# Whole slots for x, a shorter ring for s, stores in nine pieces and loads from ScalarE in a gated grid convolution

## Chip, cores and metric

The kernel runs on one core of one Trainium2 chip. The metric is the device time of the kernel in microseconds (us). PE is TensorE (PEld its weight loads), DVE VectorE, ACT ScalarE, POOL GpSimd, SP SyncE; SPq is the DMA queue that SP issues on.

## The reference

The input is 32 images of 128 channels with 96 x 96 pixels, float32. Each image is group-normalized, gated per channel, sent through a graph convolution in which a pixel sums its own, its upper and its left neighbour, and added to itself.

```python
xn = group_norm(x)                       # 32 groups of 4 channels
y = mean(xn, (2, 3))
y = sigmoid(relu(y @ fc1.T) @ fc2.T)     # one gate per image and channel
xw = (xn * y) @ gcn_w                    # over channels
agg = segment_sum(xw[src] * norm, dst)   # edges: down, right, self
out = x + agg + gcn_b
```

The weight of an edge is the product of the inverse square roots of the degrees of its ends: 1/3 inside the grid, more at the first row and column.

## The kernel before

Channels lie on the 128 partitions; an image is 9216 pixels on the free axis, in three thirds of 3072 (`TPIX`, 32 rows). Normalization, gate and 1/3 are folded into the 128 x 128 weights, so the big work of an image is: build s = x + up + left on DVE, mix s by PE with `w_scaled`, add x and a bias, store. The weights of an image need the statistics of all of it, so two images overlap: while the chunks of image t are mixed and taken, the sums, the squares and s of image t + 1 are made.

**Storage.** x lies in a ring of eleven thirds (`RING`, `x_ring`). Where an image wraps inside, its row before is copied (`copy_row`, L281) and POOL splits two instructions (`runs`). s has two buffers of a whole image, six thirds. The output overwrites x in place and is stored from there, one third at a time.

**SP** issues everything: image 0, the six parameters, then the loads as far as the ring goes, then in turn a store, two loads, two stores, a load. A load waits for the store of the third that it overwrites.

**Chunks.** An image has nine chunks of 1024 pixels in the order `ORDER`, in three slots of two PSUM banks each (chunk q in slot q % 3). A SEEDED chunk has x copied into PSUM by ACT first (`seed`, L326) and is taken by ACT (`take`, L332); an ADDED chunk is taken by DVE, which adds x (L523); the MIXED chunks, at the places 2, 5 and 8, are those of third 2, whose s is only up + left; matmuls with `w_plus_eye` (weights plus the identity, L672) add x both ways, and ACT takes them. The float32 matmul of 512 columns shows as two records. An ordinary chunk has four records, a MIXED one eight: 48 an image. The order of work on each engine is written out by hand in the loops over t.

**The turn of an image** is the chain from statistics to weights: `mix_stats` (PE, L633) sends sums and squares through the group matrix; ACT `take_moments` (L287, L290); DVE `take_dev` and `take_var` (L531, L540); ACT `guess_rstd` (Ln, Exp: L295, L297); DVE `refine_rstd` (L546 to L554); PE `mix_hidden` (L639); ACT `take_hidden` (L301); PE `mix_gate` (L644); ACT `exp_gate` (L305); DVE `scale_gate` (L558 to L566, `w_plus_eye` last); ACT `scale_weights` (L311, `w_scaled`); PE `mix_bias` (L649); ACT `take_bias` (L316). PE's part is put behind chunks by the table `after`:

```python
after[(7, 0)] = [lambda: mix_stats(t + 1)]
after[(7, 1)] = [lambda: mix_shift(t + 2)]
after[(8, 1)] = [lambda: mix_hidden(t + 1), lambda: mix_gate(t + 1), lambda: mix_bias(t + 1)]
```

The pair is the chunk's place and its half: (8, 1) is behind the last matmul of the image.

**Other work.** ACT squares x in six pieces per image (`square`, L266), each of which needs a shift from the first row (`mix_shift`, L621, which needs the group matrix `mean_mix`). DVE adds up (`add_up`, L497, thirds 0 and 1), adds left (`add_left`, L508), makes up + left at once for third 2 (`add_up_and_left`, L516) and sums two rows (L480). POOL corrects the first rows and columns of s (`edges_of_x`, `edges_of_mean`, `fix_top`, `fix_middle`, `fix_bottom_left`, `fix_bottom_right`, L408 to L462).

## Time and profile before

| | |
|---|---|
| median of 3 runs | 826.65 us (826.15 to 827.42) |
| profiled execution, own time | 827.75 us |
| profiled execution, span | 826.0 us |
| busy PE, DVE, ACT, POOL | 729.9, 709.6, 665.0, 388.0 us |
| HBM read, written | 151.32 MB, 150.99 MB |

The span reaches from the first to the last instruction of one profiled execution; its own time has the start and the end of the program around it. Busy time is the time in which an engine executes something; waiting isn't in it. A release is told as the engine that a waiting one waited for.

### The profile page before, as it was taken

The page shows a single profiled execution, that of the slowest core. Times are in us where ns is not written, and L with a number is a line of the kernel's source. Part 1 is how long each engine was busy: PE and PEld are TensorE (multiplying, and loading weights), DVE is VectorE, ACT ScalarE, POOL GpSimd, SP SyncE. Part 2 cuts the span into 40 slices and gives each one's busy share as a digit, 9 for nine tenths or more (in the row PEclk, how much of TensorE's full clock was granted, in tenths as well). Part 3 has the DMA queues.
Part 4 walks back from the last instruction along what each step waited for, and adds up shares of the span by engine and source line. Part 5 has one row for each costly group of instructions (what it writes and reads, how often), then busy time and mean ns, then how long its engine had stood idle before and what let it go on. Part 6 is the DMA issues. An engine that isn't in the chain of part 4 may idle for free.

```text
span 826.0 us, 7899 instructions
## 1 busy us (share of the span) xinstructions
PE 729.9 (88%) x1860; PEld 336.4 (41%) x1860; DVE 709.6 (86%) x832; ACT 665.0 (81%) x1031; POOL 388.0 (47%) x529
## 2 busy tenths in 40 slices
PE   1399999999999999999999999999999999999996
PEld 0244444444444444444444444444444444444442
DVE  5478999999899999989999998999999889999871
ACT  2788888889788888878888987888888788898763
POOL 3324554455454445455445545445545534545520
PEclk9999999999999999999999999999999999999998
DMA  9938999999899999989999998999999999999355
GB/s 359 430 161 334 401 391 402 390 389 382 351 400 405 392 381 386 384 365 407 384 392 381 388 383 364 407 387 389 382 387 402 392 367 382 388 378 392 154 229 229
DMA packets 28556, 302.82 MB, mean 367 GB/s; under 512 B 3296, under 2 KB 3936, under 8 KB 3936
## 3 DMA queue, kind: packets, MB, share of 16 engines
q1 hardware_dynamic: 28512, 302.33, 90.3%
q8 instruction: 16, 0.26, 0.1%
q14 instruction: 28, 0.23, 0.1%
HBM read 151.32 MB, written 150.99 MB: 366 GB/s over the span
## 4 chain that ended last, share of the span: by engine, by line
PE 78%; issue 9%; ACT 8%; DMA 3%; DVE 2%; SPq 0%; DVEq 0%; ACTq 0%
PE ps L669 52%; PE ps L672 20%; ACT junk L266 4%; DMA x_ring<-in_x 3%; ACT w_scaled L311 2%; PE ps_gate L644 2%; PE ps_gate L649 2%; PE ps_mean L633 1%; ACT hidden L301 1%; ACT expz L305 1%; DVE gate L560 1%; DVE scale L562 1%; DVE expz L558 1%; PE ps_gate L639 1%; PE ps_gate L621 0%
## 5 line engine op out<-in xcount | busy, mean ns | idle before, releaser
L669 PE MATMUL ps<-s_buf,w_scaled 128*128 128x512 f32 x1152 | 554.5, 610 | 0.0
L669 PEld LDWEIGHTS ps<-s_buf,w_scaled 128*128 128x128 f32 x1152 | 216.0, 194 | 238.7 <-issue 238.7
L266 ACT ACTIVATE junk<-x_ring,shift 128x1536 bf16<-128x1536 f32 x192 | 300.7, 1566 | 3.1
L332 ACT ACTIVATE x_ring<-ps,bias 128x1024 f32<-128x1024 f32 x192 | 212.4, 1106 | 61.5 <-PE ps L672 58.6
L508 DVE TENSOR_TENSOR s_buf<-s_buf,x_ring 128x1425 f32<-128x1425 f32 (+2 forms) x96 | 214.2, 2231 | 0.2 <-issue 0.2
L497 DVE SCALAR_TENSOR_TENSOR s_buf<-x_ring 128x2976 f32<-128x2976 f32 x64 | 213.5, 3336 | 0.3 <-DMA x_ring<-in_x 0.3
L672 PE MATMUL ps<-x_ring,w_plus_eye 128*128 128x512 f32 x384 | 196.1, 592 | 0.0
L451 POOL TENSOR_TENSOR s_buf<-s_buf,edge 128x64 f32<-128x64 f32 x32 | 101.7, 3178 | 156.7 <-DVE s_buf L508 156.7
L523 DVE SCALAR_TENSOR_TENSOR x_ring<-ps,bias,x_ring 128x1024 f32<-128x1024 f32 x96 | 123.1, 1282 | 24.7 <-PE ps L669 24.6
L672 PEld LDWEIGHTS ps<-x_ring,w_plus_eye 128*128 128x128 f32 x384 | 73.0, 190 | 91.8 <-issue 91.8
L516 DVE SCALAR_TENSOR_TENSOR s_buf<-x_ring 128x3072 f32<-128x3072 f32 x32 | 107.2, 3349 | 0.3 <-DMA x_ring<-in_x 0.3
L326 ACT ACTIVATE ps<-x_ring 128x1024 f32<-128x1024 f32 x96 | 98.0, 1021 | 6.4 <-ACT x_ring L332 0.7
L414 POOL TENSOR_TENSOR top<-row 128x95 f32<-128x95 f32 x32 | 95.2, 2974 | 0.0
L457 POOL COPY s_buf<-edge 128x32 f32<-128x32 f32 x32 | 9.2, 289 | 144.2 <-DVE s_buf L516 144.1
L462 POOL TENSOR_TENSOR s_buf<-s_buf,edge 128x32 f32<-128x32 f32 x32 | 55.1, 1722 | 2.7
L429 POOL TENSOR_SCALAR edge<-x_ring,moments 128x95 f32<-128x95 f32 (+4 forms) x38 | 15.0, 399 | 84.4 <-ACT means_junk L287 84.4
L649 PE MATMUL ps_gate<-moments,w_scaled 128*128 128x1 f32 x64 | 12.4, 264 | 40.8 <-ACT w_scaled L311 40.8
L531 DVE TENSOR_SCALAR_CACHE_REDUCE dev_junk<-stats,moments 128x6 f32<-128x6 f32 x32 | 7.0, 220 | 36.7 <-ACT means_junk L287 36.7
L266 ACT ACTIVATION_READ_ACCUMULATOR junk<-x_ring,shift 128x1 f32 x192 | 36.2, 189 | 0.0
L633 PE MATMUL ps_mean<-stats,mean_mix 128*128 128x13 f32 x64 | 11.8, 259 | 19.2 <-ACT junk L266 19.2
L311 ACT ACTIVATE w_scaled<-gcn_w,scale 128x128 f32<-128x128 f32 x32 | 12.8, 402 | 19.7 <-DVE scale L562 19.7
L633 PEld LDWEIGHTS ps_mean<-stats,mean_mix 128*128 128x128 f32 x64 | 9.7, 191 | 45.5 <-issue 45.5
(51 smaller groups left out, 355.3 us busy)
## 6 DMA issues: line engine op xcount, KB each, us to landing
x_ring<-in_x SPq DMA_DIRECT2D x96, 1536.0 KB, 11.0
out<-x_ring SPq DMA_DIRECT2D x96, 1536.0 KB, 6.1
fc<-in_fc SPq DMA_DIRECT2D x2, 64.0 KB, 11.0
mean_mix<-in_mean_mix SPq DMA_DIRECT2D x1, 64.0 KB, 12.1
gcn_w<-in_gcn_w SPq DMA_DIRECT2D x1, 64.0 KB, 11.7
eye<-in_eye SPq DMA_DIRECT2D x1, 64.0 KB, 11.4
gcn_b<-in_gcn_b SPq DMA_DIRECT2D x1, 0.5 KB, 12.0
```

The source lines that it names most:

```text
L266: nc.scalar.activation(junk[:, :], x_third(t, h // 2, h % 2 * HPIX, HPIX), ACT.Square, bias=of(shift, t), accum_out=stat(t, SQUARES + h)). ...
L326: nc.scalar.activation(ps_chunk(q), x_chunk(t, q), ACT.Identity).then_inc(seeded, 1)
L332: nc.scalar.activation(x_chunk(t, q), ps_chunk(q), ACT.Identity, bias=of(bias, t)).then_inc(act_took, 1)
L414: nc.gpsimd.tensor_tensor(r[:, 0, 1:W], row_15[:, 1:W], row_15[:, 0:W - 1], ALU.add).then_inc(edge_steps, 1)
L451: nc.gpsimd.tensor_tensor(s[:, :, 0:2], s[:, :, 0:2], edge[t % 2][:, TROWS:2 * TROWS, :], ALU.add).then_inc(s_ready[1], 1)
L462: nc.gpsimd.tensor_tensor(cells, cells, edge[t % 2][:, 2 * TROWS:H, 1], ALU.add).then_inc(s_ready[2], 1)
L497: nc.vector.scalar_tensor_tensor(out=s_flat(t, j * TPIX + skip, n), in0=x_third(t, j, skip, n), scalar=1.0, in1=x_third(t, j, skip - W, n) ...
L508: nc.vector.tensor_tensor(cells, cells, x_rows(t, j, row, n)[:, :, 0:W - 1], ALU.add).then_inc(lefts_added, 1)
L516: nc.vector.scalar_tensor_tensor(out=s_flat(t, 2 * TPIX, TPIX), in0=x_third(t, 2, -W, TPIX), scalar=1.0, in1=x_third(t, 2, -1, TPIX), op0= ...
L523: nc.vector.scalar_tensor_tensor(out=x_chunk(t, q), in0=ps_chunk(q), scalar=of(bias, t), in1=x_chunk(t, q), op0=ALU.add, op1=ALU.add).then ...
L669: last = nc.tensor.matmul(bank, w_scaled[t % 2][:, :], s_flat(t, pixel, BANK), start=kind != SEEDED, stop=kind != MIXED, skip_group_check= ...
L672: last = nc.tensor.matmul(bank, w_plus_eye[t % 2][:, :], x_third(t, j, k % THIRDS * CPIX + b * BANK, BANK), start=False, stop=True)
```

## The change

- x lies in four whole slots (twelve thirds), each slot and third with a semaphore of its own; no row copies, no split instructions. s lies in a ring of five thirds.
- ACT issues the parameters at the start (`mean_mix` first) and each later load (`load`), which waits for the stores of the image four before. SP issues the first four images, the first third in two halves, and then only stores: nine an image, one per chunk, in the order 0, 1, 2, 3, 5, 4, 6, 7, 8.
- PE: `mix_stats` behind (6, 0), `mix_hidden` behind (7, 1), `mix_gate` behind (8, 0), `mix_bias` behind (8, 1), `mix_shift` behind (5, 1).
- New orders on ACT and DVE; the two row sums are one instruction in three images of four; `refine_rstd` has one instruction less; `take_ends` moves from ACT to POOL; `fix_bottom_right` moves behind `fix_top`.
- The last image has its chunks in natural order and its MIXED chunks taken as ADDED; for them DVE adds x into the last third of s (`add_x_in_last`). Its `scale_gate` leaves out `w_plus_eye`.

```diff
 
-    RING = 11
+    SLOTS = 4
+    S_THIRDS = 5
     THIRDS = 3
...
+    ROW_0, T0, T1, T2, ENDS, ROW_95, SQUARES = range(7)
     SUMS = SQUARES
     EPS_COLUMN = SQUARES + HALVES
     STATS = EPS_COLUMN + 1
 
-    def act_takes(t, q):
-
-        return t * 6 + sum(p % KINDS != ADDED for p in range(q + 1))
-
-    def dve_takes(t, q):
-        return t * 3 + sum(p % KINDS == ADDED for p in range(q + 1))
+    def order(t):
+        return range(CHUNKS) if t == LAST else (0, 1, 6, 2, 3, 7, 4, 5, 8)
+
+    def kind(t, q):
+        return ADDED if t == LAST and q % KINDS == MIXED else q % KINDS
+
+    def taken(t, q, by_dve):
+
+        return (t * (CHUNKS // KINDS) * (1 if by_dve else 2)
+                + sum((kind(t, p) == ADDED) == by_dve for p in range(q + 1)))
 
     ctx = ExitStack()
...
+            at = t % SLOTS * PIX + j * TPIX + first
+            return x_slots[:, at:at + n]
...
+        def wait_x(engine, t, j):
+            engine.wait_ge(x_in[t % SLOTS][j], 16 * (t // SLOTS + 1))
+
+        def s_third(t, j, first, n):
+            at = (t * THIRDS + j) % S_THIRDS * TPIX + first
+            return s_ring[:, at:at + n]
...
-                    before, third = divmod(n - RING, THIRDS)
-                    sp.wait_ge(out_stored[third], 16 * (before + 1))
-                sp.dma_start(x_third(t, j, 0, TPIX),
-                             x_dram[t, :, j * TPIX:(j + 1) * TPIX]).then_inc(x_in[j], 16)
-
+                    sp.wait_ge(out_stored[j], 16 * PER_THIRD * t)
+                at = order(t)[q] * CPIX
+                sp.dma_start(out_dram[t, :, at:at + CPIX], x_chunk(t, q)).then_inc(out_stored[j], 16)
+
+            for t in range(IMAGES):
+                for q in (0, 1, 2, 3, 5, 4, 6, 7, 8):
+                    store(t, q)
             for j in range(THIRDS):
-                load(0, j)
-            for dst, src in ((mean_mix, mean_mix_dram), (gcn_w, gcn_w_dram), (eye, eye_dram),
-                             (fc1, fc1_dram), (fc2, fc2_dram), (gcn_b, gcn_b_dram)):
-                sp.dma_start(dst[:, :], src).then_inc(params_in, 16)
-            def store(t, j):
-                sp.wait_ge(act_took, act_takes(t, (3, 6, 8)[j]))
-                if j != 2:
-                    sp.wait_ge(dve_took, dve_takes(t, (1, 7)[j]))
-                if t:
-                    sp.wait_ge(out_stored[j], 16 * t)
-                sp.dma_start(out_dram[t, :, j * TPIX:(j + 1) * TPIX],
-                              x_third(t, j, 0, TPIX)).then_inc(out_stored[j], 16)
-
-            loads = ((n // THIRDS, n % THIRDS) for n in range(THIRDS, IMAGES * THIRDS))
-
-            def load_next(count):
-                for t, j in islice(loads, count):
-                    load(t, j)
-
-            load_next(RING - THIRDS)
-            for t in range(IMAGES):
-                store(t, 0)
-                if t:
-                    load_next(2)
-                store(t, 1)
-                store(t, 2)
-                load_next(1)
-            for j in range(THIRDS):
-                sp.wait_ge(out_stored[j], 16 * IMAGES)
+                sp.wait_ge(out_stored[j], 16 * PER_THIRD * IMAGES)
 
         @block.scalar
         def _(act):
-            nc.scalar.preload_act_table_set("natural_log_exp_and_others")
-
             def take_shift(t):
 
                 act.wait_ge(shift_mixed, t + 1)
...
+            def load(t, j):
+                act.wait_ge(out_stored[j], 16 * PER_THIRD * (t - SLOTS + 1))
+                act.dma_start(x_third(t, j, 0, TPIX),
+                              x_dram[t, :, j * TPIX:(j + 1) * TPIX]).then_inc(x_in[t % SLOTS][j], 16)
+
+            act.dma_start(mean_mix[:, :], mean_mix_dram).then_inc(mean_mix_in, 16)
+            for dst, src in ((fc1, fc1_dram), (fc2, fc2_dram), (gcn_w, gcn_w_dram), (gcn_b, gcn_b_dram), (eye, eye_dram)):
+                act.dma_start(dst[:, :], src).then_inc(params_in, 16)
+            nc.scalar.preload_act_table_set("natural_log_exp_and_others")
...
-            for h in range(HALVES - 1):
+            for h in range(HALVES):
                 square(0, h)
-            take_ends(0)
-            square(0, HALVES - 1)
             take_moments(0)
+            take_shift(1)
             guess_rstd(0)
             seed(0, 0)
             take_hidden(0)
             exp_gate(0)
+            square(1, 0)
+            act.wait_ge(params_in, N_PARAMS)
             scale_weights(0)
+            square(1, 1)
             take_bias(0)
-            take_shift(1)
-            square(1, 0)
             for t in range(IMAGES):
                 soon, later = t + 1 < IMAGES, t + 2 < IMAGES
                 if soon:
-                    copy_rows(t + 1)
-                    square(t + 1, 1)
-                take(t, 0)
-                seed(t, 3)
-                if soon:
+                    take(t, 0)
+                    seed(t, 3)
                     square(t + 1, 2)
-                take(t, 2)
-                if soon:
                     square(t + 1, 3)
-                take(t, 3)
-                seed(t, 6)
-                if soon:
-                    take_ends(t + 1)
+                    take(t, 2)
+                    take(t, 3)
+                    seed(t, 6)
                     square(t + 1, 4)
-                take(t, 5)
-                if soon:
+                    if t and t + 3 < IMAGES:
+                        load(t + 3, 1)
                     square(t + 1, 5)
-                take(t, 6)
-                if soon:
+                    if t and t + 3 < IMAGES:
+                        load(t + 3, 2)
+                    take(t, 5)
                     take_moments(t + 1)
+                    if later:
+                        take_shift(t + 2)
+                    guess_rstd(t + 1)
+                    take(t, 6)
+                    take_hidden(t + 1)
                     seed(t + 1, 0)
-                    guess_rstd(t + 1)
-                if later:
-                    take_shift(t + 2)
-                    square(t + 2, 0)
-                if soon:
-                    take_hidden(t + 1)
                     exp_gate(t + 1)
+                    if later:
+                        square(t + 2, 0)
+                    if t + 4 < IMAGES:
+                        load(t + 4, 0)
                     scale_weights(t + 1)
-                take(t, 8)
-                if soon:
+                    take(t, 8)
+                    if later:
+                        square(t + 2, 1)
                     take_bias(t + 1)
+                else:
+                    take(t, 0)
+                    seed(t, 3)
+                    take(t, 3)
+                    seed(t, 6)
+                    take(t, 6)
 
         @block.gpsimd
         def _(pool):
...
                     fix_middle(t)
                 if t + 1 < IMAGES:
+                    ends(t + 1)
                     edges_of_x(t + 1)
                     fix_bottom_left(t + 1)
                     edges_of_mean(t + 1)
                     fix_top(t + 1)
+                    fix_bottom_right(t + 1)
...
-                dve.wait_ge(x_in[j - 1], 16 * (t + 1))
-                if wraps_after(t, j - 1):
-                    dve.wait_ge(row_copied, rows_copied(t, j - 1))
+            def sum_first_row(t):
+                if t == 0:
+                    dve.wait_ge(first_rows_in, 16)
+                else:
+                    wait_x(dve, t, 0)
+                nc.vector.reduce_sum(stat(t, ROW_0), x_third(t, 0, 0, W),
+                                     axis=mybir.AxisListType.X).then_inc(rows_summed, 1)
+
+            def sum_last_row(t):
+                wait_x(dve, t, 2)
+                nc.vector.reduce_sum(stat(t, ROW_95), x_third(t, 2, TPIX - W, W),
+                                     axis=mybir.AxisListType.X).then_inc(rows_summed, 1)
+
+            def sum_rows(t):
+
+                if t % SLOTS == SLOTS - 1 or t == LAST:
+                    sum_last_row(t)
+                    if t < LAST:
+                        sum_first_row(t + 1)
...
-                    dve.wait_ge(rest_summed, 3 * t + 1)
-                cells = s_rows(t, j * TROWS + row, n)[:, :, 1:W]
-                nc.vector.tensor_tensor(cells, cells, x_rows(t, j, row, n)[:, :, 0:W - 1], ALU.add).then_inc(lefts_added, 1)
+                    dve.wait_ge(rest_summed, 2 * t + 1)
+                cells = s_rows(t, j, row, n)[:, :, 1:W]
+                nc.vector.tensor_tensor(cells, cells, x_rows(t, j * TROWS + row, n)[:, :, 0:W - 1],
+                                        ALU.add).then_inc(lefts_added, 1)
 
             def add_up_and_left(t):
 
-                wait_row_before(t, 2)
-                dve.wait_ge(x_in[2], 16 * (t + 1))
-                if t >= 2:
-                    dve.wait_ge(chunk_mixed, (t - 1) * CHUNKS)
-                nc.vector.scalar_tensor_tensor(out=s_flat(t, 2 * TPIX, TPIX), in0=x_third(t, 2, -W, TPIX), scalar=1.0,
+                wait_x(dve, t, 1)
+                wait_x(dve, t, 2)
+                if t:
+                    dve.wait_ge(chunk_mixed, (t - 1) * CHUNKS + 4)
+                nc.vector.scalar_tensor_tensor(out=s_third(t, 2, 0, TPIX), in0=x_third(t, 2, -W, TPIX), scalar=1.0,
                                                in1=x_third(t, 2, -1, TPIX), op0=ALU.mult, op1=ALU.add,
                                                accum_out=stat(t, T2)).then_inc(rest_summed, 1)
+
+            def add_x_in_last():
+
+                dve.wait_ge(s_ready[2], S_STEPS[2] * IMAGES)
+                s = s_third(LAST, 2, 0, TPIX)
+                nc.vector.tensor_tensor(s, s, x_third(LAST, 2, 0, TPIX), ALU.add).then_inc(last_added, 1)
 
             def take(t, q):
                 dve.wait_ge(chunk_mixed, t * CHUNKS + q + 1)
...
                 nc.vector.tensor_scalar(of(newton, t), of(vgg, t), 0.5 / 3.0, 0.5, ALU.mult, ALU.add).then_inc(rstd_steps, 1)
-                dve.wait_ge(rstd_steps, t * 3 + 2)
-                nc.vector.tensor_tensor(of(rstd_3, t), of(guess, t), of(newton, t), ALU.mult).then_inc(rstd_steps, 1)
-                dve.wait_ge(rstd_steps, t * 3 + 3)
+                dve.wait_ge(rstd_steps, t * 2 + 2)
                 dve.wait_ge(dev_ready, t + 1)
-                nc.vector.tensor_tensor(of(pooled, t), of(rstd_3, t), of(dev, t), ALU.mult).then_inc(pooled_ready, 1)
+                nc.vector.scalar_tensor_tensor(out=of(pooled, t), in0=of(guess, t), scalar=of(newton, t), in1=of(dev, t),
+                                               op0=ALU.mult, op1=ALU.mult).then_inc(pooled_ready, 1)
 
             def scale_gate(t):
                 dve.wait_ge(expz_ready, t + 1)
...
                 take(t, 1)
-                if soon:
-                    add_up(t + 1, 1)
+                add_up(t + 1, 1)
+                add_up_and_left(t + 1)
                 take(t, 4)
-                if soon:
-                    add_up_and_left(t + 1)
-                    sum_row(t + 1, H - 1)
-                if later:
-                    sum_row(t + 2, 0)
-                if soon:
-                    start_top(t + 1)
-                    take_dev(t + 1)
-                    take_var(t + 1)
-                    end_top(t + 1)
-                    refine_rstd(t + 1)
+                take_var(t + 1)
+                take_dev(t + 1)
+                refine_rstd(t + 1)
+                end_top(t + 1)
                 take(t, 7)
-                if soon:
-                    scale_gate(t + 1)
-                    add_left(t + 1, 1, 0, TROWS)
+                scale_gate(t + 1)
+                add_left(t + 1, 1, 0, TROWS)
+            add_x_in_last()
+            for q in range(CHUNKS):
+                if kind(LAST, q) == ADDED:
+                    take(LAST, q)
 
         @block.tensor
         def _(pe):
             def mix_shift(t):
-                pe.wait_ge(row_0_summed, t + 1)
+                pe.wait_ge(rows_summed, 2 * t + 1)
                 if t >= 2:
                     pe.wait_ge(bias_ready, t - 1)
...
-                        f()
-
-            pe.wait_ge(params_in, N_PARAMS)
+                    if (q, b) in after:
+                        after[q, b]()
+
+            pe.wait_ge(mean_mix_in, 16)
             mix_shift(0)
+            pe.wait_ge(first_rows_in, 16)
             for b in range(BANKS):
                 opened = nc.tensor.matmul(ps_chunk(0)[:, b * BANK:(b + 1) * BANK], mean_mix[:, :],
                                           x_third(0, 0, b * BANK, BANK), start=True, stop=True)
             opened.then_inc(seeded, 1)
             mix_stats(0)
+            mix_shift(1)
+            pe.wait_ge(params_in, N_PARAMS)
             mix_hidden(0)
             mix_gate(0)
             mix_bias(0)
-            pe.wait_ge(bias_ready, 1)
-            mix_shift(1)
-
             for t in range(IMAGES):
                 after = {}
-                if t + 1 < IMAGES:
-                    after[(7, 0)] = [lambda: mix_stats(t + 1)]
-                    if t + 2 < IMAGES:
-                        after[(7, 1)] = [lambda: mix_shift(t + 2)]
-                    after[(8, 1)] = [lambda: mix_hidden(t + 1), lambda: mix_gate(t + 1), lambda: mix_bias(t + 1)]
+                if t < LAST:
+                    after[6, 0] = lambda: mix_stats(t + 1)
+                    after[7, 1] = lambda: mix_hidden(t + 1)
+                    after[8, 0] = lambda: mix_gate(t + 1)
+                    after[8, 1] = lambda: mix_bias(t + 1)
+                if t + 2 < IMAGES:
+                    after[5, 1] = lambda: mix_shift(t + 2)
                 for q in range(CHUNKS):
                     mix_chunk(t, q, after)
 
```

## Rows read from the trace of the kernel before

**Rows 1.** The page: one engine line of part 1, the chain by engine.
```profile
PE 729.9 (88%) x1860; PEld 336.4 (41%) x1860; DVE 709.6 (86%) x832; ACT 665.0 (81%) x1031; POOL 388.0 (47%) x529
...
PE 78%; issue 9%; ACT 8%; DMA 3%; DVE 2%; SPq 0%; DVEq 0%; ACTq 0%
```

**Rows 2.** Windows, a period: length, busy PE, PEld, DVE, ACT, POOL, clock, DMA share, GB/s.
```profile
393.00:417.19 24.19, 22.27 (x59) 10.30 (x58) 22.14 (x27) 20.65 (x33) 12.18 (x16) 1.00 0.97 391
```

**Rows 3.** Waits, 400.00 to 424.19: who waited for whom, us in total, times, longest.
```profile
ACT hidden L301 <- PE ps_gate L639: 0.8, 1, 0.8
...
DVE expz L558 <- ACT expz L305: 0.8, 1, 0.8
...
ACT w_scaled L311 <- DVE scale L562: 0.6, 1, 0.6
...
PE ps_gate L649 <- ACT w_scaled L311: 1.3, 1, 1.3
```

**Rows 4.** Timeline, PE behind two turns: start, duration, engine, line, operation.
```profile
209.23 6.23 PE L669 MATMUL ps<-s_buf,w_scaled 128*128 128x512 f32 x10
...
406.14 4.54 PE L669 MATMUL ps<-s_buf,w_scaled 128*128 128x512 f32 x10
```

**Rows 5.** Windows around the longer turn at 209, columns as in rows 2.
```profile
208.00:209.00 1.00, 0.01 (x1) 0.01 (x1) 0.90 (x5) 0.47 (x2) 0.00 (x0) 1.00 1.13 459
...
211.00:213.50 2.50, 2.50 (x4) 0.99 (x3) 2.50 (x2) 2.33 (x4) 1.30 (x1) 0.50 0.99 423
```

**Rows 6.** Timeline, the start and the end of the span.
```profile
14.30 3.36 DVE L516 SCALAR_TENSOR_TENSOR s_buf<-x_ring 128x3072 f32<-128x3072 f32 x1 [0.28 <-DMA x_ring<-in_x]
...
28.41 0.57 PE L633 MATMUL ps_mean<-stats,mean_mix 128*128 128x13 f32 x2 [7.40 <-ACT junk L266]
...
34.15 0.15 DVE L558 TENSOR_SCALAR expz<-expz 128x1 f32<-128x1 f32 x1 [1.64 <-ACT expz L305]
...
796.75 0.15 DVE L558 TENSOR_SCALAR expz<-expz 128x1 f32<-128x1 f32 x1 [0.58 <-ACT expz L305]
...
818.91 1.11 ACT L332 ACTIVATE x_ring<-ps,bias 128x1024 f32<-128x1024 f32 x1 [4.04 <-PE ps L672]
```

**Rows 7.** Timeline, DVE's large instructions in one period.
```profile
405.71 3.32 DVE L508 TENSOR_TENSOR s_buf<-s_buf,x_ring 128x3040 f32<-128x3040 f32 x1
...
408.94 3.25 DVE L497 SCALAR_TENSOR_TENSOR s_buf<-x_ring 128x2976 f32<-128x2976 f32 x1
...
412.12 1.28 DVE L523 SCALAR_TENSOR_TENSOR x_ring<-ps,bias,x_ring 128x1024 f32<-128x1024 f32 x1
...
417.92 3.35 DVE L516 SCALAR_TENSOR_TENSOR s_buf<-x_ring 128x3072 f32<-128x3072 f32 x1
```

**Rows 8.** Timeline, ACT behind `mix_stats`.
```profile
423.72 0.17 ACT L287 ACTIVATE means_junk<-ps_mean 128x6 f32<-128x6 f32 x1
...
424.02 0.29 ACT L290 ACTIVATE offset_sq<-shift,moments 128x1 f32<-128x1 f32 x1
```

**Rows 9.** Timeline, SP's DMA issues: start, time of issuing.
```profile
416.99 0.33 SPq L230 DMA_DIRECT2D out<-x_ring  x1
...
417.41 1.35 SPq L216 DMA_DIRECT2D x_ring<-in_x  x2
```

**Rows 10.** DMA issues by line: count, KB each, median us from issue to landing.
```profile
x_ring<-in_x SPq DMA_DIRECT2D x96, 1536.0 KB, 11.0
...
out<-x_ring SPq DMA_DIRECT2D x96, 1536.0 KB, 6.1
```

**Rows 11.** Windows for the DMA rate, columns as in rows 2.
```profile
13.00:17.00 4.00, 0.20 (x1) 0.20 (x2) 3.72 (x3) 0.00 (x0) 2.59 (x1) 1.00 0.92 325
...
18.00:44.00 26.00, 13.22 (x28) 6.44 (x27) 13.59 (x20) 19.66 (x32) 11.58 (x21) 1.00 1.01 430
...
402.00:412.00 10.00, 8.46 (x25) 4.22 (x24) 8.99 (x12) 8.02 (x12) 4.82 (x8) 1.00 1.01 429
...
412.00:413.00 1.00, 1.00 (x3) 0.38 (x2) 1.00 (x3) 0.27 (x2) 0.91 (x3) 1.00 0.96 295
```

230 lines of the change are left out of this document (106 added, 124 removed).

## Prediction

> **What bounds the kernel now.** I read the page first: busy shares, the slices, the chain [rows 1]. PE is busy 88%, DVE 86%, ACT 81%, and 78% of the chain is PE. Such shares can't choose between engines this close, so I cut out one steady image, one period of 24.19 us [rows 2]: PE 22.27 busy, DVE 22.14, ACT 20.65, DMA share 0.97 at 391 GB/s. An image moves 9.44 MB (six transfers of 1.57 MB).
>
> Then the waits inside one period [rows 3]: ACT for `mix_hidden` 0.8, DVE for ACT's exp 0.8, ACT for DVE's scale 0.6, PE for `w_scaled` 1.3. These are the links of one serial turn between two images (`mix_hidden`, `mix_gate`, `scale_gate`, `scale_weights`, `mix_bias`), and the next image's matmuls start only behind it. That turn is the bound: PE idles in it, the others wait inside it. The 48 big matmul records of an image step by 0.43 (ten take 4.5 with the last one's drain [rows 4]): 20.6 us; the rest of the 24.19 is turn and small matmuls.
>
> Six of the 32 images are longer by 1.7 us: ten matmuls take 6.23 instead of 4.54 behind the turn [rows 4], and the granted clock reads 0.50, the 1.2 GHz level, after PE had been idle for nearly all of the microsecond from 208 [rows 5]. That, too, belongs to the turn.
>
> Last the two ends. DVE's `scale_gate` of image 0 starts at 34.15, that of image 31 at 796.75, the span ends at 826.0 [rows 6]. So: 34.15 + 31 periods (762.6, 24.6 each) + 29.25.
>
> **The change, part by part.** All times from one `scale_gate` (DVE) to the next.
>
> *The turn.* `mix_stats` moves from behind the first half of chunk 7 to behind that of chunk 6; `mix_hidden` and `mix_gate` go between the halves of chunks 7 and 8, so PE streams while the others answer. The DVE order, by the durations and the steps between starts of [rows 7] (start to start an instruction takes up to 0.1 less than its duration): `scale_gate` 0.9, left add 3.2, up add 3.2, row sums 0.3, half a left add 1.6, take 1.2, up add 3.4, third add 3.3: 17.1. `mix_stats` needs the third add, so it starts at 17.2. Take 4 ends at 18.4. The moments come some 0.4 and the offset 0.7 behind `mix_stats` (these two steps are 0.30 apart [rows 8]; the 0.4 is my estimate from ACT's free start), `take_var` right after take 4; ahead of Ln and Exp there is no seed any more: guess at 19.0. Refining is one instruction shorter: 0.7, to 19.75. The second half of the left add 1.65, take 7 1.2: 22.6. Meanwhile PE: chunk 7 starts when take 4 frees its banks, 18.5, to 20.2; `mix_hidden`; half of chunk 8, 1.72, `mix_gate` at 22.0; exp comes out at 22.65. Both paths end together: a period of 22.7, 22.8 with some issue time. So the turn is worth 1.4 us an image and DVE becomes the tightest engine: it can hardly go below the 22.14 it is busy now.
>
> *The clock.* PE now waits in small pieces (about 0.4 at `mix_stats`, 0.2 at chunk 7, 1 at the bias). I expect the six 1.7 us dips to go, and keep 1.7 for a slow start.
>
> *Loads on ACT.* ACT is busy 20.65 of a period [rows 2], some 21.0 with the small gaps between instructions, and the new order keeps that (square behind square costs 0.2 more twice; the ends go to POOL, 0.28). Added are three DMA issues. The trace has none on ACT; on SP a store takes 0.33, and two loads behind it 1.35, so up to about 0.8 for one [rows 9]. At 0.34 each ACT needs 22.0 and its square 5 still ends before 17.2: nothing. Below zero it can't go. At 0.82, two of them stand ahead of `take_moments`, which then comes at 19.2 instead of 17.7: a period of 24.3. I take the small value, as an engine already working on a square can cover its sequencer. Each load also waits for stores of the image four before; everything of ACT is queued behind. The takes in question end 12 to 15 us earlier, and a store lands in a median 6.1 us [rows 10], so the wait is nothing while stores land within 12.
>
> *Ring sizes.* Twelve thirds of x instead of eleven: ample. s falls from six thirds to five: the third add now needs chunk 3 of the same image mixed, at about 10.7 plus, and starts at 13.8. Covered by 3 us; if chunk 3 came later than that, DVE would be late one for one. POOL's right edge moves behind `fix_top`, ready 1.7 into the next period; chunk 2 wants it at 5.5. The row copies and POOL's split instructions vanish, off the path.
>
> *Output in nine pieces, two queues.* Here is the bound from below. Loads alone ran at 430 GB/s for 26 us, stores alone (those issued at 404) at 429 [rows 11]: 9.44 MB then take 21.95. In the mixed period the engines were busy 0.97 of 24.19, 23.46: 1.5 lost, and one row shows where: 295 GB/s in the microsecond in which the stores give way to a load. Whether two queues lose that is not in the trace: 0 or 1.5. Small packets: from 13 to 17 us six small transfers pass, and 325 instead of 430 is 0.98 us lost. The change adds six transfers an image, of larger packets: 0 to 0.98. So 21.95 to 24.4; I take the middle, 23.2, since the trace has neither packets of 4 KB nor two queues. That is longer than the 22.8 of the compute: DMA becomes the bound while loads run, 28 periods; the last three load nothing and take 22.8.
>
> The six small transfers show a cost by count. The Trainium skill ("DMA: Bandwidth & Descriptors", section Bandwidth) goes further: batch transfers to 1 MiB or more, with 341 GB/s measured at 1 MB; the pieces here are 0.5 MB. An estimate by that page of the Trainium skill, stores at 341 and loads at 430, is 24.8 us an image and a total of about 811. The trace agrees for a lone transfer and not for a queue: the last store needs 6.0 us to the end of the span where 430 GB/s would need 3.7, yet queued ones run at 430 [rows 6, 11].
>
> *Start.* Now `mean_mix` is queued behind all of image 0, the six squares wait for it, and `mix_stats` comes at 28.41, though the last third of x had landed when its add began at 14.30 [rows 6]. After: `mean_mix` is issued at once, half of the first third can be squared from about 6, and the squares end soon after the last third. The parameters beside it push that from 14.3 to 15.2. The third add 3.4 and a row sum: `mix_stats` at 19.0, 9.4 earlier. The rest takes 5.2 (5.7 now): `scale_gate` at 24.2.
>
> *End.* After `scale_gate` the last image: left add 3.2 to 3.9; adding x to its last third 3.3, to 7.2; six takes by DVE, the last bound by PE, which has 36 records instead of 48: last take at 18.6. The last store has 0.5 MB instead of 1.57, 2.4 us less than the 6.0 now: 22.1 instead of 29.25.
>
> **Sum.** 24.2 + 28 x 23.2 + 3 x 22.8 + 22.1 + 1.7 = 766.0, against the profiled span of 826.0. Its own time was 827.75 and the median of the runs 826.65; I add the median's 0.65 above the span: 767. The saving is 60: 10 at the start, 7 at the end, 43 in the periods.
>
> **Rivals.**
>
> A. Two queues run at full rate: the compute's 22.8 holds everywhere. For it: 430 in both pure directions; against: DVE must then idle only 0.7 a period. 24.2 + 31 x 22.8 + 22.1 + 1.7 + 0.65 = 755.5. Chance 0.23.
>
> B. Issuing loads costs ACT 0.82 each, or a load waits there: 24.3 a period, 802. For it: the 0.84 rows; against: those stood behind stores on SP. Chance 0.10.
>
> C. The pieces and the mixing cost their full bound, 24.4: 24.2 + 28 x 24.4 + 68.4 + 24.5 = 800. For it: the 295 row; against: it lasts a microsecond. Chance 0.10.
>
> F. Each piece has a cost of its own that a full queue doesn't hide: stores pass at the 325 GB/s of the window with small transfers, 14.5 us an image, loads at 430, 11.0: 25.5 and a total of 24.2 + 714 + 68.4 + 24.5 = 831, slower than before. Against: those transfers have rows of 512 bytes or less, the pieces 4 KB. Chance 0.03. (The 1 MiB rule of the Trainium skill, "DMA: Bandwidth & Descriptors", section Bandwidth, would put this case at 811.)
>
> D. Slower: a loop through the stores. ACT waits at a load for stores that land late, meanwhile takes nothing, so the next stores are later. It decides from a landing time of 12 us on; each microsecond past that is one a period. The whole is slower than before from a period of 25.1 (24.2 + 31 x 25.1 + 24.5 = 827); a landing at 14.5 us gives 25.3, and 833. For it: loads now take a median 11.0 to land in a shared queue [rows 10]; against: stores go in a queue of their own. Chance 0.03.
>
> E. The turn does not get shorter, another wait takes its place: the period stays 24.2, so 24.2 + 750 + 24.5 = 799; only the ends gain. For it: DVE is busy 22.14 already. Chance 0.06.
>
> **How the numbers follow.** The forecast has 0.45: its own range, the DMA period between 22.9 and 23.7, is 758 to 781. With A wholly and B, C and E at 799 to 802 the range goes to 748 to 803. A measurement of this kernel tells 0.2% from no change. Slower are D and F less the strip about no change: 0.05 and 0.01; faster 0.94.
>
> **What the profile after would show.** First the steady period: 23.2 with DMA share at 1 if DMA bounds, and waits of ACT or DVE for x (`x_slots<-in_x`); with a share below 0.97 and 22.8 it is A. PE's wait for `w_scaled` should fall from 1.27 to about 1, without the waits between; PEclk without 0.5. B shows as ACT idle or DMA rows of 0.8 on ACT's queue ahead of `take_moments`; D as ACT waiting for `out`. `mix_stats` of image 0 at 19, `scale_gate` at 24, the end 22 behind the last `scale_gate`. The forecast is wrong if the period is under 22.5 or over 23.9: then a DVE step is shorter than its row, or the DMA rate of mixed queues isn't between 387 and 430.

## Result: 803.0 us, 2.8% faster, where 767 was predicted

The changed kernel takes 803.04 us (median of 4 runs, 800.58 to 806.34), against 826.65 before: a ratio of 0.9716 [0.9678 to 0.9754]. It is faster, as forecast, but by 23.6 us where the sum said 60, and just above the range of 748 to 803.

The page of the changed kernel first: its span, the engine line, the chain by engine (compare [rows 1]) and the DMA issues (line, engine, count, KB each, median us from issue to landing; compare [rows 10]). The profiled execution's own time was 800.58.

```profile
span 798.4 us, 8294 instructions
...
PE 731.0 (92%) x1848; PEld 329.3 (41%) x1848; DVE 710.5 (89%) x780; ACT 657.4 (82%) x990; POOL 364.5 (46%) x549
...
PE 52%; DMA 32%; ACT 8%; issue 4%; DVE 2%; ACTq 1%; SPq 0%; DVEq 0%
...
out<-x_slots SPq DMA_DIRECT2D x288, 512.0 KB, 9.1
x_slots<-in_x ACTq DMA_DIRECT2D x84, 1536.0 KB, 9.6
```

The chain went from 3% DMA to 32%. That reads like the forecast "DMA becomes the bound", but the next view says otherwise. These are windows of the changed kernel, columns as in [rows 2]: three periods, 4 us within the second, and 500 us of the steady part.

```profile
128.55:151.19 22.64, 22.32 (x59) 9.99 (x58) 21.97 (x25) 20.41 (x32) 12.14 (x18) 1.00 1.02 395
246.56:275.50 28.94, 24.90 (x59) 11.36 (x58) 21.97 (x24) 20.83 (x32) 8.68 (x17) 0.88 0.91 355
252.00:256.00 4.00, 3.81 (x6) 1.94 (x7) 3.78 (x4) 2.84 (x5) 3.91 (x4) 0.50 1.06 423
395.86:418.50 22.64, 22.32 (x59) 9.98 (x58) 21.97 (x25) 20.43 (x32) 12.14 (x18) 1.00 0.99 384
418.50:443.64 25.14, 22.13 (x60) 10.02 (x59) 21.89 (x24) 20.71 (x32) 11.83 (x17) 1.00 1.01 395
100.00:600.00 500.00, 466.80 (x1181) 209.93 (x1182) 451.12 (x497) 420.93 (x633) 230.74 (x349) 0.97 0.99 389
```

A DMA bound in every period should make all of them alike. Instead there are two kinds: 18 of the 31 periods take 22.60 to 22.70 us, 13 take 24.1 to 28.9. The mean is 24.21, from image 0's `scale_gate` at 25.61 to image 31's at 776.05: 750.44 over 31. The long ones add 750.4 - 31 x 22.65 = 48 us, 2.2 of it in the first period, which belongs to the start (it is 24.0 to 31.1 in every run below that computes).

What the long ones wait for stands in the waits of the changed kernel (who, for whom, us in total, times, longest), first of the compute engines, then of SP.

```profile
ACT w_scaled L285 <- DMA out<-x_slots: 30.5, 12, 3.6
...
PE ps_gate L651 <- ACT w_scaled L285: 43.4, 31, 4.0
```

```profile
SPq L227 <- DMA out<-x_slots: 55.8, 30, 4.0
```

ACT stands 12 times before `scale_weights` until a store has landed, once in each long period but the first. L285 is that activation; the wait belongs to `load(t + 4, 0)`, which is issued just ahead of it and waits for the stores of the same third of image t. The timeline of the changed kernel shows such a turn (start, duration, engine, line, operation, idle time before it and its releaser):

```profile
246.36 0.17 ACT L279 ACTIVATE expz<-ps_gate 128x1 f32<-128x1 f32 x1 [0.84 <-PE ps_gate L646]
...
251.29 0.33 ACTq L308 DMA_DIRECT2D x_slots<-in_x  x1
251.73 0.40 ACT L285 ACTIVATE w_scaled<-gcn_w,scale 128x128 f32<-128x128 f32 x1 [3.62 <-DMA out<-x_slots]
...
252.19 0.59 PE L651 MATMUL ps_gate<-moments,w_scaled 128*128 128x1 f32 x2 [4.04 <-ACT w_scaled L285]
252.64 7.21 PE L670 MATMUL ps<-s_ring,w_scaled 128*128 128x512 f32 x10
```

The load is issued at 251.29, the weights follow 0.44 later, and PE has been idle for 4.04. Then its clock is at 0.50, the 1.2 GHz level (window 252 to 256 above), and the next ten large matmuls, which took 4.54 in [rows 4], take 7.21. That explains the period: 22.65 + 3.62 of waiting + 2.67 for the clock = 28.94. The period from 418.50 had 2.58 of waiting and an idle PE for 3.01, its clock stayed at 1.00, and it takes 25.14: 22.65 + 2.5. Over all 12, the waits are 30.5 us and the matmuls behind nine of them take 17.0 longer than 4.54 each; together that is the loss to within 2 us. The length of the pause alone does not decide on the clock: behind an idle PE of 1.82 us in the turn at 373 the matmuls took 6.23.

Why the store was so late I read from the turn with the smaller wait, 418.50. The timeline of the changed kernel has ACT's takes of places 2 and 3 in one row, and SP's issues of the two stores in single rows; chunks 0, 1 and 2 of an image, its first third, are at places 0, 1 and 3, so `load(t + 4, 0)` needs the store of place 3.

```profile
405.97 2.10 ACT L304 ACTIVATE x_slots<-ps,bias 128x1024 f32<-128x1024 f32 x2
...
409.10 0.33 SPq L229 DMA_DIRECT2D out<-x_slots  x1
```

Take 2 ends at 407.0, take 3 at 408.1, yet SP issues the store of place 2 only at 409.10 and that of place 3 behind it. What SP waited for is L227, its own wait in `store`: before a piece goes out, all three pieces of that third of the image before must have landed. For place 2 (chunk 6, third 2) the last of these is place 8 of the image before, issued at 398.71, whose landing time the line view of that store gives as:

```profile
DMA to landing us min/median/max: 10.3/10.3/10.3
```

398.71 + 10.3 = 409.0: SP was held until there, and with it the store of place 3, which had no reason of its own to wait. The chain of waits of the changed kernel goes on from it (start, duration, what):

```profile
409.53 12.65 DMA out<-x_slots
422.18 0.02 issue
422.20 0.34 ACTq L308
...
422.64 0.41 ACT w_scaled L285
```

The square ahead of the load starts at 418.39 and covers it: in the undisturbed turn at 395.72 the load was issued 0.05 behind the start of that square. So ACT was ready to issue it at 418.4, 10.4 us behind the end of take 3, and a landing by 419.6 (422.20 less the 2.58 for which the engine stood idle) would have cost nothing. These 11.5 us I call the room of the load. SP had spent 1.4 of them, and the landing took 12.65: 409.53 + 12.65 = 422.18. Two landing times stand in a row, joined by the order of SP's queue.

### The profile page after: what moved, and what is told of

Same layout as the page of the kernel before. It is cut to its first block, busy times and chain, and to the rows that moved or that the text cites. A ratio compares the mean times of both kernels' runs of the same rounds, so it can differ in the third digit from the quotient of the medians.

```text
span 798.4 us, 8294 instructions
## 1 busy us (share of the span) xinstructions
PE 731.0 (92%) x1848; PEld 329.3 (41%) x1848; DVE 710.5 (89%) x780; ACT 657.4 (82%) x990; POOL 364.5 (46%) x549
## 4 chain that ended last, share of the span: by engine, by line
PE 52%; DMA 32%; ACT 8%; issue 4%; DVE 2%; ACTq 1%; SPq 0%; DVEq 0%
PE ps L670 39%; DMA out<-x_slots 30%; PE ps L673 10%; ACT junk L254 3%; ACT x_slots L304 3%; DMA eye<-in_eye 2%; PE ps_gate L651 1%; ACT w_scaled L285 1%; DVE s_ring L504 1%; PE ps_mean L635 1%; ACTq L308 1%; DVE x_slots L526 0%; DVE s_ring L513 0%; DVE s_ring L493 0%; PE ps_gate L646 0%
## 5 line engine op out<-in xcount | busy, mean ns | idle before, releaser
L670 PE MATMUL ps<-s_ring,w_scaled 128*128 128x512 f32 x1152 | 569.8, 624 | 0.4 <-issue 0.4
L254 ACT ACTIVATE junk<-x_slots,shift 128x1536 bf16<-128x1536 f32 x192 | 301.1, 1568 | 8.2 <-DMA x_slots<-in_x 1.8
L670 PEld LDWEIGHTS ps<-s_ring,w_scaled 128*128 128x128 f32 x1152 | 212.6, 197 | 219.2 <-issue 218.1
L304 ACT ACTIVATE x_slots<-ps,bias 128x1024 f32<-128x1024 f32 x189 | 205.9, 1100 | 28.9 <-PE ps L670 24.0
L504 DVE TENSOR_TENSOR s_ring<-s_ring,x_slots 128x1425 f32<-128x1425 f32 (+2 forms) x96 | 214.1, 2230 | 0.0
L493 DVE SCALAR_TENSOR_TENSOR s_ring<-x_slots 128x2976 f32<-128x2976 f32 x64 | 211.2, 3300 | 2.5 <-DMA x_slots<-in_x 2.5
L673 PE MATMUL ps<-x_slots,w_plus_eye 128*128 128x512 f32 x372 | 190.0, 592 | 0.0
L430 POOL TENSOR_TENSOR s_ring<-s_ring,edge 128x64 f32<-128x64 f32 x32 | 104.7, 3273 | 135.4 <-DVE s_ring L504 135.4
L526 DVE SCALAR_TENSOR_TENSOR x_slots<-ps,bias,x_slots 128x1024 f32<-128x1024 f32 x99 | 126.4, 1277 | 17.6 <-PE ps L670 17.6
L513 DVE SCALAR_TENSOR_TENSOR s_ring<-x_slots 128x3072 f32<-128x3072 f32 x32 | 109.2, 3411 | 6.8 <-PE ps L670 6.2
L285 ACT ACTIVATE w_scaled<-gcn_w,scale 128x128 f32<-128x128 f32 x32 | 12.6, 393 | 31.2 <-DMA out<-x_slots 30.5
## 6 DMA issues: line engine op xcount, KB each, us to landing
eye<-in_eye ACTq DMA_DIRECT2D x1, 64.0 KB, 19.9
```

Of the source, the lines that this page charges most:

```text
L254: nc.scalar.activation(junk[:, :], x_third(t, 0, h * HPIX, HPIX), ACT.Square, bias=of(shift, t), accum_out=stat(t, SQUARES + h)).then_inc( ...
L304: nc.scalar.activation(x_chunk(t, q), ps_chunk(q), ACT.Identity, bias=of(bias, t)).then_inc(act_took, 1)
L430: nc.gpsimd.tensor_tensor(s[:, :, 0:2], s[:, :, 0:2], edge[t % 2][:, TROWS:2 * TROWS, :], ALU.add).then_inc(s_ready[1], 1)
L493: nc.vector.scalar_tensor_tensor(out=s_third(t, j, skip, n), in0=x_third(t, j, skip, n), scalar=1.0, in1=x_third(t, j, skip - W, n), op0=A ...
L504: nc.vector.tensor_tensor(cells, cells, x_rows(t, j * TROWS + row, n)[:, :, 0:W - 1], ALU.add).then_inc(lefts_added, 1)
L513: nc.vector.scalar_tensor_tensor(out=s_third(t, 2, 0, TPIX), in0=x_third(t, 2, -W, TPIX), scalar=1.0, in1=x_third(t, 2, -1, TPIX), op0=ALU ...
```

## Two explanations, and the runs that tell them apart

**T, DMA time.** The first reading of the result: the DMA engines are full. Their share is 0.99, the chain is 32% DMA, and the 24.2 of the mean period is what the packets need; the waits are only where fullness shows. Then moving a wait does nothing, and the kernel stays near 800.

**W, the wait.** DMA has room. The loss comes from the place of `load(t + 4, 0)`: it waits for a store issued half a period earlier and has the whole turn queued behind it. Put where it finds the stores landed, the kernel gives the compute period of 22.65 throughout, and about 755.

In all diffs below "-" is the changed kernel. All ratios are to the kernel before, from runs beside it.

**The load later.** The load of the first third moves from the turn into the next image's squares: it is then issued 19.0 us behind the end of take 3 (398.30 against 379.3), where ACT was ready for it after 10.4. The room, up to the landing that would delay ACT's next take, grows from 11.5 to 20.1.

```diff
@@ body of the loop over t, ACT
                     square(t + 1, 3)
+                    if t and t + 3 < IMAGES:
+                        load(t + 3, 0)
...
                         square(t + 2, 0)
-                    if t + 4 < IMAGES:
-                        load(t + 4, 0)
                     scale_weights(t + 1)
```

> The changed kernel with ACT's load of the first third (the one that ACT waited up to 3.6 us for) issued 9 us later, in the next period behind square 3. Theory T, the DMA engines are full (24.0 us of packets an image): the waits for stores go, the period becomes an even 24.0 to 24.2, the time 792 to 798. Rival W, DMA would keep up and the wait itself is the loss: a period of 22.65 throughout and 757 to 762.

Measured: 754.57 us, ratio 0.9121 [0.9108 to 0.9135], 8.8% faster than before and 6% faster than the changed kernel, 2.4 us below the range of W. T falls. The same windows, now of this kernel:

```profile
395.86:418.50 22.64, 22.32 (x60) 9.98 (x59) 21.96 (x25) 20.49 (x32) 11.99 (x18) 1.00 1.02 417
100.00:600.00 500.00, 492.74 (x1281) 220.13 (x1280) 484.70 (x534) 452.27 (x684) 265.31 (x375) 1.00 1.02 417
```

Every period but the first (24.25) is 22.60 to 22.83, and the same engines move 417 GB/s where the changed kernel had 389, at a share that rose only from 0.99 to 1.02. The stores take even longer to land, and SP waits for them longer, but nothing of the turn stands behind either:

```profile
SPq L227 <- DMA out<-x_slots: 91.4, 58, 3.4
...
out<-x_slots SPq DMA_DIRECT2D x288, 512.0 KB, 11.0
```

**Whole thirds as stores, load where it was.** Three stores of 1.5 MB an image instead of nine pieces.

```diff
-                for q in (0, 1, 2, 3, 5, 4, 6, 7, 8):
-                    store(t, q)
+                for j in range(THIRDS):
+                    store(t, j)
```

Here `store` waits for all takes of the third.

> The changed kernel with three stores of a whole third (1.57 MB) an image instead of nine pieces. T with a cost of pieces (a packet of 4096 bytes takes 159 ns, one of 12288 takes 460, so 0.4 us an image): DMA needs 23.5, but the stores land later and ACT waits for them more often: 788 to 802. Pieces cost nothing: only the later landing is left, 805 to 820. W expects the same 805 to 820.

Measured: 762.54 us, 0.9211 [0.9196 to 0.9226]. Both theories missed; I had counted only that the store starts later. What I had overlooked is the second link: with one store a third SP's wait for the image before comes a whole period after that store and never blocks (SP has no wait for `out` left but that at the end). In the waits of this kernel ACT's is nearly gone, though a store takes a median 11.5 us to land (besides, 2.4 us before a take, in four images):

```profile
ACT w_scaled L285 <- DMA out<-x_slots: 1.3, 1, 1.3
```

**Both edits.**

> Both edits: whole-third stores and the first third's load issued later. T with a cost of pieces: a period of 23.4 to 23.6, 775 to 782. T without: 24.0, 792 to 798, like the late load alone. W: 757 to 762.

Measured: 757.97 us, 0.9157 [0.9142 to 0.9173]. Within the range of W; behind a first period of 25.20 all are 22.60 to 22.82. It is 3.4 us behind the late load with pieces, of which the end has 2.5: the last store is 1.5 MB, and the span ends 24.9 behind the last `scale_gate` instead of 22.3. That is what the nine pieces are worth.

**Half the bytes of the loads.** ACT's loads bring only the first half of each third, so the rest of x is stale from image 4 on.

```diff
-                act.dma_start(x_third(t, j, 0, TPIX),
-                              x_dram[t, :, j * TPIX:(j + 1) * TPIX])...
+                act.dma_start(x_third(t, j, 0, TPIX // 2),
+                              x_dram[t, :, j * TPIX:j * TPIX + TPIX // 2])...
```

> The changed kernel, in which each load by ACT brings only the first half of its third (the other half of the slot keeps old data, so the output from image 4 on is not the reference's); a quarter of the DMA bytes is gone, all waits and instructions stay. T and W both expect the compute's own period, 22.65, from end to end, without waits for stores and without the slower clock: 24.9 + 31 x 22.65 + 22.4 + 2 = 752 to 760. If it stays above 775, something other than DMA makes the long periods.

Measured: 759.47 us, 0.9175 [0.916 to 0.919]. Stores now land in a median 4.2 us, and the waits go without moving anything, but for one early 2.8. So the loss hangs on landing time under load, and W's two remedies (an early landing, a late wait) give the same period, 22.64. Fewer bytes don't make it shorter, so 22.64 is compute.

**The changed kernel once more,** in another series of runs, to see that it is not these runs that differ.

> The changed kernel as it is, beside the others of this call, since moving one load gave 754.6 and the packets of that run were faster too (loads 476 ns a packet on average, 500 in the changed kernel's profile). Theory L, the wait of ACT for late stores makes the long periods: 798 to 806 again. Rival M, the DMA engines were slower in the first measurement for a reason outside the kernel: near 755 to 765 now, with few waits for stores.

Measured: 804.0 us, 0.9737 [0.9698 to 0.9775]; ACT waits 11 times, 29.5 us in all. The effect repeats.

**The load behind `take_bias`.** A place between the two: behind the turn, but ahead of the next image's first take.

```diff
-                    if t + 4 < IMAGES:
-                        load(t + 4, 0)
                     scale_weights(t + 1)
...
                     take_bias(t + 1)
+                    if t + 4 < IMAGES:
+                        load(t + 4, 0)
```

> The first third's load is issued at the end of the same iteration, behind w_scaled, take 8, a square and the bias: some 3 us later than in the changed kernel, 6 us earlier than in the late variant. Theory L: the stores have landed or the wait is short and w_scaled no longer stands behind it: 754 to 765. If the price were the DMA engines' rate, as the changed kernel: within 1% of it.

Measured: 775.19 us, 0.937 [0.9348 to 0.9393], so my 754 to 765 missed by 10. The waits of this kernel:

```profile
ACT x_slots L304 <- DMA out<-x_slots: 19.4, 19, 1.2
...
SPq L227 <- DMA out<-x_slots: 178.2, 58, 4.8
```

The room is 14.2 us behind the end of take 3 (391.1 to 405.3 in one such period), and the landing is late by 1 us, in 19 images instead of 12. From the third to the 29th all periods take 22.9 to 23.9, none of them 22.65. The first take stands behind the wait, and PE's `mix_stats` waits 18.0 us in all for ACT's squares. So 2.7 us more room (14.2 against 11.5) were worth 29 us, and 5.9 more (20.1, the late load) another 21.

**What DMA alone can do.** No computation at all: x goes in and straight out, `out` being x itself. First loads on ACT's queue and pieces on SP's:

> All compute left out: x goes in and out unchanged, loads of a third by ACT, stores in pieces of 0.5 MB by SP, as deep as the four slots allow (the output is x). It measures the DMA engines' period by itself: 22.0 to 22.5 an image, 705 to 725, if mixed queues cost nothing but the pieces; 23.9 and 765 to 775 by the sum of losses of the first explanation (1.5 for mixing, 0.4 for pieces).

then whole thirds, load and store in turn, all on SP's queue:

> All compute left out, loads and stores of whole thirds alternating in SP's one queue, eight loads ahead, as the kernel before issued them: 21.95 an image, 703 to 715, if changing direction costs nothing; 23.5 and 750 to 760 if the 1.5 us an image of the kernel before belongs to one queue that changes direction.

Measured: 722.74 and 711.26 us. The windows of the two:

```profile
100.00:600.00 500.00, 0.00 (x0) 1.00 1.02 422
```

```profile
100.00:600.00 500.00, 0.00 (x0) 1.00 1.01 430
```

9.44 MB at 430 GB/s are 21.95 us, at 422 22.35. So alternating reads and writes in one queue costs nothing against the pure directions of [rows 11], and two queues with pieces cost 0.4 together. The 24.2 us of packets that T saw in the changed kernel can't all have been work, then: a share of 0.99 went with 389 GB/s there, of 1.02 with 417 under the late load, of 1.01 with 430 here.

**SP's semaphores apart.** One semaphore for each slot and third, so that SP waits only for image t-4 and never blocks; the load stays where the change put it.

```diff
-                if t:
-                    sp.wait_ge(out_stored[j], 16 * PER_THIRD * t)
+                if t >= SLOTS:
+                    sp.wait_ge(out_stored[t % SLOTS][j], 16 * PER_THIRD * (t // SLOTS))
```

> The changed kernel with a store semaphore for each slot and third, so that SP no longer waits, before the first store of a third, for the stores of that third of the image just before (up to 4 us in the changed kernel, with the store of place 3 queued behind it). If that is a link of the loop: the store of place 3 is issued at once, 1.4 us earlier in the period looked at, ACT waits less and in fewer periods: 775 to 798. If only ACT's wait counts and the landing is set by the DMA queues alone: 800 to 806, as before.

Measured: 768.18 us, 0.9281 [0.9234 to 0.9328], 7 us less than the range I had for "a link of the loop". The waits of this kernel:

```profile
ACT w_scaled L286 <- DMA out<-x_slots: 12.5, 7, 3.8
```

SP's wait is gone, and with it 36 of the 49 us between the changed kernel (804.0 in the second series) and the late load. The rest goes with 7 waits at the load, in which only the landing time is left. The link in SP was the greater part.

**Loads by SP again.** SP issues the later loads ahead of the stores of places 2, 5 and 6, ACT issues none of them.

```diff
+                    if q in (2, 5, 6) and t and t + 3 < IMAGES:
+                        j = (2, 5, 6).index(q)
+                        sp.wait_ge(out_stored[j], 16 * PER_THIRD * t)
+                        load(t + 3, j)
                     store(t, q)
```

> The later loads issued by SP between the stores, each of them for a third whose stores are a period old; ACT issues only the parameters. If what counts is that no engine of the compute waits for a store: the period is 22.65 and the time 753 to 760. If loads need a queue of their own, they come behind the stores and x is late: over 765.

Measured: 784.33 us, 0.9484 [0.9454 to 0.9513]. The waits of SP in this kernel, and one of DVE:

```profile
SPq L227 <- DMA out<-x_slots: 342.0, 49, 14.5
```

```profile
DVE stats L473 <- DMA x_slots<-in_x: 20.9, 15, 2.2
```

The wait only changes its victim: SP is held, the loads behind it are late, and DVE waits for x. Behind a first period of 24.92 nine take 22.63 to 22.77, then all but the last 23.0 to 24.8. Taking the loads off ACT is no remedy; a single issuing queue with waits in it is worse than ACT at the right place.

**Late load, own semaphores, and PE's first wait cut.** The third edit goes for the start: `mix_hidden(0)` waits for the two small matrices it reads instead of for all parameters.

> Late load, own semaphores, and PE's first mix_hidden waiting only for the two small weights it needs instead of all parameters. The period stays at the compute's 22.65, so only the start gains, about 1 us: 752 to 755, beside 754.6 of the late load alone. Above 756 the waits would matter in a way not seen.

Measured: 759.35 us, 0.9173 [0.9148 to 0.9198], slower than the late load alone and above the 756 named. `scale_gate` of image 0 came at 24.59, 1 us earlier than in the changed kernel, as meant; but the first period took 31.14, and the timeline shows where:

```profile
32.67 7.39 PE L674 MATMUL ps<-s_ring,w_scaled 128*128 128x512 f32 x10 [5.67 <-issue]
```

PE stood for 5.67 us with no releaser named in the profile, and then its ten matmuls took 7.39. That this was the clock is not shown: the windows of these microseconds read 1.00.

**Late load and own semaphores only.**

> Late load and own semaphores, without the split wait for the parameters. The steady periods of e8 were 22.64 as hoped, but its first one was 31.1 instead of 24.3, with 5.7 us in which PE waited for nothing the profile shows. If the split wait at the start brings that: 753.5 to 755.5 here, as the late load alone. If the semaphores do, or chance from compile to compile: 757 to 761.

Measured: 754.91 us, 0.9129 [0.9114 to 0.9144]; no such stall. What PE had waited for is found from code and timeline. Chunk 0 needs the three steps of POOL's `fix_top`. The first two of them, and DVE's left add that starts near them, are these in the kernel with the split wait:

```profile
25.50 3.31 DVE L508 TENSOR_TENSOR s_ring<-s_ring,x_slots 128x3040 f32<-128x3040 f32 x1
25.71 3.28 POOL L425 TENSOR_TENSOR s_ring<-s_ring,edge 128x62 f32<-128x62 f32 x1
28.94 3.29 POOL L427 COPY s_ring<-top 128x96 f32<-128x96 f32 x1
```

and these in that of the late load (here, without the split wait, POOL's two take 0.32 and 0.26 as well):

```profile
25.58 0.32 POOL L421 TENSOR_TENSOR s_ring<-s_ring,edge 128x62 f32<-128x62 f32 x1
25.84 0.26 POOL L423 COPY s_ring<-top 128x96 f32<-128x96 f32 x1
26.52 3.40 DVE L504 TENSOR_TENSOR s_ring<-s_ring,x_slots 128x3040 f32<-128x3040 f32 x1
```

With `scale_gate` a microsecond earlier, DVE's add was under way when POOL began, and POOL's steps took ten times as long, each to about the end of a DVE add (the second of these from 28.74, 3.37 long). The third step ends at 32.58 and PE starts at 32.67. This is read from one trace of each kernel; no run changed POOL or DVE to test it. With the load late, the semaphores bring nothing (754.57 and 754.91 are the same), and the 5.67 came with the split wait. The best kernel stays the one with the late load.

## Why the prediction was wrong

**The step that failed** is in "Loads on ACT": "The takes in question end 12 to 15 us earlier, and a store lands in a median 6.1 us, so the wait is nothing while stores land within 12." Three things were wrong in it. The 6.1 of [rows 10] was measured under the old order of transfers; under the changed order the median is 9.1, and the one followed above took 12.65. The store isn't issued when the take ends: SP was held by its own wait for the image before (up to 4.0 us, L227), which the sum didn't look at. And the wait was put at nothing, with `scale_weights`, and so PE and its clock, queued behind it. The runs put 49 us there, 36 of them through SP's link.

The mechanism stood among the rivals, as D and within B ("or a load waits there"), at a chance of 0.03 and a part of 0.10. D's threshold of 12 us was about right: 11.5, or 10.1 with SP's delay. Its price, one microsecond a period for each microsecond of lateness, was not: 12 of 31 periods pay 1.4 to 6.3, and the periods between are untouched; that a pause lets the queues empty for the next ones fits this, but is argued and not shown. B's 802 agrees in the number only, as issuing a load cost ACT 0.33 each.

**"DMA becomes the bound", 23.2 us.** Also wrong, and it hid the first error: the sum came out with DMA filling the period, so a wait for DMA seemed included. It was half of two suspected losses. The first, 1.5 us for mixing directions and queues, was taken from the busy share of 0.97, read as a measure of work; the DMA alone runs mixed traffic at 430. The second, 0.98 for small packets, was at most 0.4. The true figure for this traffic is 22.35, below the compute's 22.65. But only by 0.3: with the queues this full, landing times are 9 to 11 us, and that is what the wait ran into.

**What held.** The turn: both paths were summed to 22.7, 22.8 with issue time; the periods without a wait measure 22.60 to 22.70. Loads on ACT: 0.33 each, hidden, the value taken (0.34) against the 0.82 bound. Ring sizes: in the steady part no engine waits for a third of x, and under the late load none for one of s. In the changed kernel DVE's third add waited 9 times for PE, at most 0.7 us, each time in one of the nine periods with slow matmuls; the prediction had named that condition (chunk 3 coming late). The end: 798.4 - 776.05 = 22.35 against 22.1. The start: `scale_gate` at 25.61 against 24.2; 0.5 of the 1.4 lies ahead of `mix_stats` (19.48 against 19.0), and 1.0 in PE's wait for `eye` (24.59 with that wait cut). `eye` is the last of the parameters, was issued on ACT's queue behind the others and landed 19.9 us later:

```profile
23.87 0.58 PE L641 MATMUL ps_gate<-pooled,fc 128*128 128x1 f32 x2 [2.27 <-DMA eye<-in_eye]
```

The clock: the six dips of before were to go; the turn's own did, but the waits brought new ones. With the late load, a kernel that was not the one predicted, rival A's mechanism comes true: 755.5 was its sum, 754.57 the measurement. That the two are so close is in part luck, as the periods came out 2.6 us shorter in all than A's and the start 1.3 longer. A had a chance of 0.23, because of the 1.5 and 0.98 just named.

The Trainium skill ("DMA: Bandwidth & Descriptors", section Bandwidth) asks for transfers of 1 MiB or more and gives 341 GB/s at 1 MB; an estimate from that figure, stores at 341, has the pieces of 0.5 MB cost some 2.8 us an image. The runs do not bear it out: here they cost at most 0.4 in a full queue (22.35 against 21.95), and at the end of the kernel they gain 2.5.

## What to carry to other kernels

For each DMA wait on an engine that computes, ask two questions: when was the store it needs issued, with every wait ahead of it in the issuing queue, and what stands behind the wait. Place a load where nearly a whole period lies between the last take and it, and nothing of a serial turn behind. A busy share of the DMA engines near 1 says that something is always in flight, not that they could carry no more; a kernel with the same transfers and no computation gives the real bound, and landing times must be taken for the new traffic, not the old.

## What the hardware showed that was not expected

- Reads and writes in turn in one queue ran at 430 GB/s on one core, as fast as either direction alone; in two queues, with pieces of 0.5 MB, at 422.
- A pause of the compute is not made up: DMA fell to 355 GB/s in the period of 28.94, and the next took 22.70, no less than the others.
- PE idle for 4.04 us before a turn went on at the lower level of its clock (0.50) and took 7.21 us for ten matmuls; idle for 3.01 us in another turn it went on at 1.00 with 4.54, and idle for only 1.82 in a third it took 6.23.
- Beside a long add of DVE, POOL's small steps of 0.32 and 0.26 us took 3.28 and 3.29. PE stalled for 5.67 behind them. This is read from the start of one kernel and was not tried by itself.
- Open is why the stores of the changed kernel, at 389 GB/s of 422 possible, land in 9.1 us and those of the kernel before, at 387, in 6.1, though they are three times as large; that they land in 4.2 with half the load bytes says only that it is the traffic beside them.
